# Context attention and low-rank expert block: new order of unit items, sums kept in x, and wi products placed ahead of the routing

## The diff under test

In block 2 the table UNIT_AT has other places: the output product "out2" of a unit goes from 73.3 to 98.3, the products with the values move, and so do the sums on POOL. The output products are added straight into x, where a separate accumulator was added to x at the end. PE gets filler products (hold) before the last items of the last unit and after them. In block 3 the wi halves of six hidden tiles go ahead of the second halves: four before the transposes of the routing, two between them and the spread products; the hidden tiles use six banks in place of four. The gate products start by batch. POOL's memsets wait for the routing ("hot"). The stacks wait for x by batch.

```diff
--- before.py
+++ after.py
@@ -61,10 +61,10 @@
 
 PAIRS2, UNITS2 = 8, 16
 UNIT_US = 23.5
-UNIT_AT = {"q2": 0.0, "k2": 2.1, "score2": [4.3, 5.7, 10.7, 16.4], "tails2": [12.1, 14.2], "msplit2": 17.8, "v2":
-           24.2, "turn2": 24.9, "wide2": 27.1, "exp2": [28.5, 29.9, 34.9, 38.5, 39.2, 46.3], "pv2": [37.0, 42.0, 43.4,
-           44.2, 45.6, 54.1], "sum2": {1: 40.6, 2: 42.7, 3: 54.8, 4: 55.5, 5: 57.0}, "evac2": 56.3, "den2": 59.8,
-           "att2": 68.4, "out2": 73.3}
+UNIT_AT = {"q2": 0.0, "k2": 2.8, "score2": [5.7, 14.2, 17.1, 19.2], "tails2": [8.5, 11.4], "msplit2": 21.4, "v2":
+           24.2, "turn2": 25.6, "wide2": 28.5, "exp2": [29.9, 31.3, 37.0, 41.3, 42.0, 46.3], "sum2": {1: 39.2, 2:
+           43.4, 3: 48.4, 4: 54.1, 5: 59.1}, "pv2": [39.9, 44.2, 45.6, 56.3, 57.0, 57.7], "evac2": 59.8, "den2": 62.0,
+           "att2": 74.1, "out2": 98.3}
 
 
 def unit_order():
@@ -445,7 +445,7 @@
 
         FILL = {("out", 0, 1): 3, ("out", 1, 1): 2, ("f1", 0, 0): 1, ("score", 1, 1, 0, 0): 2, ("center", 0, 2): 1}
 
-        def stack_pe_items(pe, z):
+        def stack_pe_items(pe, z, c):
             def fill(it, dst):
                 hold(pe, dst, FILL.get(it, 0))
 
@@ -562,6 +562,7 @@
                     fill(it, e_bank(slot)[:, 0:S])
                 if k == 3:
                     src = x
+                    x_is(c["x"])(pe, b)
                 elif k == 0 and not z.has(("f2", b), it):
                     src = h
                     pe.wait_ge(ln_applied, z.after("ln", ("apply", b, 3), it))
@@ -1410,10 +1411,9 @@
...
-        acc2 = carve(T)
...
@@ -1545,9 +1545,16 @@
             pe.wait_ge(s2["ready"], 3)
             does = {"q2": q2, "k2": k2, "v2": v2, "score2": score2, "tails2": tails2, "turn2": turn2, "wide2": wide2, "exp2": exp2, "pv2": pv2,
                     "den2": den2, "out2": out2}
+            last_out = ("out2", UNITS2 - 1)
+            spare = s_bank(z.use("s", last_out)[0] + 1)
+            holds = {("pv2", UNITS2 - 1, KT2 - 1): 1, ("den2", UNITS2 - 1): 1, last_out: 2}
             for it, _ in z.order:
+                if it in holds:
+                    pe.wait_ge(s_free, z.room("s", last_out, 2))
+                    hold(pe, spare, holds[it])
                 if it[0] in does:
                     does[it[0]](it)
+            hold(pe, spare, 1)
 
         def b2_act(act, c):
             z = c["stretch2"]
@@ -1681,20 +1688,16 @@
             def out2(it):
                 u = it[1]
                 slot, at = z.use("s", it)
-                if u < 2:
-                    ve.wait_ge(s2["acc"], 2)
-                else:
+                if u >= 2:
                     ve.wait_ge(s_free, z.after("s", ("out2", u - 2)))
                 ve.wait_ge(s_full, at + 1)
-                ve.tensor_tensor(cols(acc2, u % 2), s_bank(slot), cols(acc2, u % 2), ALU.add)\
-                  .then_inc(s_free, 1)
+                ve.tensor_tensor(cols(x, u % 2), s_bank(slot), cols(x, u % 2), ALU.add)\
+                  .then_inc(s_free if u < UNITS2 - 2 else x_ready, 1)
 
             x_is(c["x"])(ve, 1)
             ve.memset(nmp2[:, :, :], 0.0).then_inc(s2["ready"], 1)
             ve.memset(onesb2[:, :], 1.0).then_inc(s2["ready"], 1)
             ve.memset(ones2[:, :], 1.0).then_inc(s2["ready"], 1)
-            ve.memset(cols(acc2, 0), 0.0).then_inc(s2["acc"], 1)
-            ve.memset(cols(acc2, 1), 0.0).then_inc(s2["acc"], 1)
             ve.wait_ge(s2["loaded"], 16)
             ve.tensor_scalar(cond1[:, 0:B], condT[:, :], 1.0, None, ALU.add).then_inc(s2["gain"], 1)
             ve.wait_ge(s2["gain"], 1)
@@ -1712,9 +1715,8 @@
             for it, _ in z.order:
                 if it[0] in does:
                     does[it[0]](it)
-            for b in range(B):
-                ve.wait_ge(s_free, z.after("s", ("out2", UNITS2 - 2 + b)))
-                ve.tensor_tensor(cols(x, b), cols(x, b), cols(acc2, b), ALU.add).then_inc(x_ready, 1)
+            x_is(c["x"] + 1)(ve, 1)
+            ve.memset(cond1[:, 0:B], 0.0).then_inc(s_free, B)
 
         def b2_pool(gp, c):
             z = c["stretch2"]
@@ -1788,39 +1790,48 @@
         s3 = dict(zip(TIMES3, events))
         spent3 = [n if FIRST <= 3 <= LAST else 0 for n in TIMES3.values()]
 
+        AHEAD3 = 6
+
         def b3_pe(pe, c):
+
+            def first_half(f):
+                b, t = f // FT, f % FT
+                pe.matmul(bank(f % AHEAD3), wi3[:, P * t:P * (t + 1)], cols(xn, b), start=True, stop=False)
+
             ln_pe(pe, c["ln"], x, x_is(c["x"]))
             hold(pe, bank(7), 3)
             pe.wait_ge(s3["loaded"], 16 * LOADS3)
-            pe.wait_ge(ln_done, 2 * c["done"] + 2)
             for t in range(TT):
-                mm = pe.matmul(bank(0)[:, 8 * t:8 * t + 8], xn[:, P * t:P * (t + 1)], rw3, start=True, stop=True)
+                if t % (TT // B) == 0:
+                    pe.wait_ge(ln_done, 2 * c["done"] + t // (TT // B) + 1)
+                mm = pe.matmul(bank(6)[:, 8 * t:8 * t + 8], xn[:, P * t:P * (t + 1)], rw3, start=True, stop=True)
             mm.then_inc(s3["route_mm"], 1)
             for b in range(B):
                 pe.matmul(bank(4 + b), wa3, cols(xn, b), start=True, stop=True).then_inc(s3["low_mm"], 1)
-            hold(pe, bank(7), 1)
+            for f in range(FT):
+                first_half(f)
             pe.wait_ge(s3["hot"], 1)
             for t in range(TT):
-                tr = pe.transpose(bank(2 + t // 4)[0:8, P * (t % 4):P * (t % 4 + 1)], hot3[:, t, :], ident)
+                tr = pe.transpose(bank(6 + t // 4)[0:8, P * (t % 4):P * (t % 4 + 1)], hot3[:, t, :], ident)
             tr.then_inc(s3["turned"], 1)
             for b in range(B):
+                pe.wait_ge(s3["low"], b + 1)
+                first_half(FT + b)
                 pe.wait_ge(s3["mask"], b + 1)
                 pe.matmul(bank(6 + b), spread3[0:8, :], mask3[0:8, b * S:(b + 1) * S], start=True, stop=True)\
                   .then_inc(s3["spread_mm"], 1)
             for f in range(B * FT):
                 b, t = f // FT, f % FT
+                if f >= AHEAD3:
+                    pe.wait_ge(s3["hid"], f - AHEAD3 + 1)
+                    first_half(f)
                 pe.wait_ge(s3["masked"], b + 1)
-                if f >= 4:
-                    pe.wait_ge(s3["hid"], f - 3)
-                elif f >= 2:
-                    pe.wait_ge(s3["mask"], 2)
-                pe.matmul(bank(f % 4), wi3[:, P * t:P * (t + 1)], cols(xn, b), start=True, stop=False)
-                pe.matmul(bank(f % 4), wb3[:, P * t:P * (t + 1)], cols(masked3, b), start=False, stop=True)\
+                pe.matmul(bank(f % AHEAD3), wb3[:, P * t:P * (t + 1)], cols(masked3, b), start=False, stop=True)\
                   .then_inc(s3["hid_mm"], 1)
             for b in range(B):
                 pe.wait_ge(s3["hid"], FT * (b + 1))
                 for t in range(FT):
-                    mm = pe.matmul(bank(4 + b), wo3[:, t], hid3[:, t, b * S:(b + 1) * S], start=(t == 0),
+                    mm = pe.matmul(bank(6 + b), wo3[:, t], hid3[:, t, b * S:(b + 1) * S], start=(t == 0),
                                    stop=(t == FT - 1))
                 mm.then_inc(s3["out_mm"], 1)
 
@@ -1831,19 +1842,19 @@
                 act.activation(cols(low3, b), bank(4 + b), ACT.Copy).then_inc(s3["low"], 1)
             for b in range(B):
                 act.wait_ge(s3["turned"], 1)
-                act.activation(mask3[0:8, b * S:(b + 1) * S], bank(2 + b)[0:8, :], ACT.Copy).then_inc(s3["mask"], 1)
+                act.activation(mask3[0:8, b * S:(b + 1) * S], bank(6 + b)[0:8, :], ACT.Copy).then_inc(s3["mask"], 1)
             act.wait_ge(s3["loaded"], 16 * LOADS3)
             for f in range(B * FT):
                 b, t = f // FT, f % FT
                 act.wait_ge(s3["hid_mm"], f + 1)
-                act.activation(hid3[:, t, b * S:(b + 1) * S], bank(f % 4), ACT.Relu, bias=vec3[:, t:t + 1])\
+                act.activation(hid3[:, t, b * S:(b + 1) * S], bank(f % AHEAD3), ACT.Relu, bias=vec3[:, t:t + 1])\
                    .then_inc(s3["hid"], 1)
 
         def b3_dve(ve, c):
             ln_dve(ve, c["ln"], xn)
             ve.wait_ge(s3["loaded"], 16 * LOADS3)
             ve.wait_ge(s3["route_mm"], 1)
-            ve.tensor_tensor(route3[:, :, :], bank(0)[:, 0:64].rearrange("p (t e) -> p t e", t=TT),
+            ve.tensor_tensor(route3[:, :, :], bank(6)[:, 0:64].rearrange("p (t e) -> p t e", t=TT),
                              rb3.unsqueeze(1).broadcast_to([P, TT, 8]), ALU.add).then_inc(s3["route"], 1)
             ve.wait_ge(s3["route"], 1)
             for t in range(TT):
@@ -1876,7 +1887,7 @@
                           [rows, :, i, 2 * p:2 * p + 2, 16 * i + HD:16 * i + HD + 1], 1.0).then_inc(setup_done, 1)
             for b in range(B):
                 ve.wait_ge(s3["out_mm"], b + 1)
-                ve.scalar_tensor_tensor(cols(x, b), bank(4 + b), vec3[:, 4:5], cols(x, b), ALU.add, ALU.add)\
```

(8 more changed lines are left out.)

## The program it belongs to

```python
# block 2: x = x + _L1_xcond_ref(ctx_1024, _layernorm(x), ...): 16 heads of 64, keys = 154 context + 512 own tokens
kv_in = jnp.concatenate((x, lat), axis=-2)
q = jnp.einsum('bld,ed->ble', lat, Wq)
kv = jnp.einsum('bld,ed->ble', kv_in, Wkv)
...
w = jax.nn.softmax(logits.astype(jnp.float32), axis=-1).astype(logits.dtype)
out = jnp.einsum('bhqk,bhkd->bhqd', w, v)
return jnp.einsum('ble,de->bld', out, Wo)

# block 3: x = x + _L1_ffn_ref(_layernorm(x), ...): 8 experts, rank 4
logits = jnp.einsum('bsd,ed->bse', x, gate_W) + gate_b
top1 = jnp.argmax(jax.nn.softmax(logits, axis=-1), axis=-1)
base = jnp.einsum('bsd,fd->bsf', x, wi_W) + wi_b
for i in range(lora_A.shape[0]):
    lora = jnp.einsum('bsr,fr->bsf', jnp.einsum('bsd,rd->bsr', x, lora_A[i]), lora_B[i])
    inter = jax.nn.relu(base + lora)
    expert_out = jnp.einsum('bsf,df->bsd', inter, wo_W) + wo_b
    mask = (top1 == i).astype(x.dtype)[..., None]
    out = out + mask * expert_out
```

## Baseline

| | us |
|---|---|
| median of 3 runs | 3263.07 |
| lowest and highest run | 3258.29, 3272.04 |
| profiled execution, its own time | 3272.75 |
| its span in the trace | 3269.9 |
| PE busy | 2898.2 (89%) |
| DVE busy | 2097.7 (64%) |
| ACT busy | 1911.0 (58%) |
| POOL busy | 829.6 (25%) |
| granted TensorE clock, mean | 0.959 |

### Profiler output for the unedited kernel

How to read it: one execution, slowest core, us unless ns; L and a number is a source line. 1 busy time by engine, 2 the same in 40 slices (tenths; PEclk the granted TensorE clock), 3 DMA queues, 4 the chain that set the end, 5 groups by cost and what they waited for, 6 DMA issues and landing times.

```text
span 3269.9 us, 44850 instructions
## 1 busy us (share of the span) xinstructions
PE 2898.2 (89%) x15711; PEld 1035.8 (32%) x15711; DVE 2097.7 (64%) x3628; ACT 1911.0 (58%) x2677; POOL 829.6 (25%) x1327
## 2 busy tenths in 40 slices
PE   7999999869989898998989866989989898998978
PEld 2474433322322223232222221232323223232236
DVE  4317777548486774957668377668485775948634
ACT  5533443427667584766758534758566684766742
POOL 0003556612312222222222102212222222222211
PEclk9999999979999998999999877999999999999999
DMA  1101000001111111111111101011111111111130
GB/s 46 59 1 26 1 1 1 11 20 38 41 30 36 42 33 41 32 38 43 39 30 40 34 7 42 23 38 39 49 27 38 44 28 41 39 42 35 36 130 7
DMA packets 125513, 110.10 MB, mean 34 GB/s; under 512 B 49982, under 2 KB 116076, under 8 KB 125292
## 3 DMA queue, kind: packets, MB, share of 16 engines
q1 hardware_dynamic: 114924, 97.80, 10.1%
q10 hardware_dynamic: 10368, 9.44, 1.0%
HBM read 41.96 MB, written 0.52 MB: 13 GB/s over the span
## 4 chain that ended last, share of the span: by engine, by line
PE 68%; DVE 17%; ACT 5%; issue 4%; POOL 2%; SPq 1%; ACTq 1%; DMA 1%; DVEq 0%; POOLq 0%
PE ps L524 12%; DVE arena L812 7%; PE ps L469 7%; PE ps L498 3%; PE ps L640 3%; PE ps L655 3%; PE ps L597 3%; PE ps L541 3%; PE ps L583 2%; PE ps L1521 2%; PE ps L1509 2%; PE ps L532 2%; PE ps L572 2%; PE ps L553 2%; PE ps L1467 2%
## 5 line engine op out<-in xcount | busy, mean ns | idle before, releaser
L680 ACT ACTIVATE arena<-ps 128x1024 f32<-128x1024 f32 x960 | 934.7, 1022 | 246.6 <-PE ps L498 236.5
L812 DVE TENSOR_REDUCE arena<-ps 128x1 f32<-128x512 f32 x1536 | 965.0, 684 | 125.3 <-PE ps L469 115.7
L524 PE MATMUL ps<-arena 128*32 128x512 f32 x3840 | 504.1, 606 | 2.2 <-ACT arena L699 1.1
L469 PE MATMUL ps<-arena 49*128 49x512 bf16 x1536 | 313.3, 404 | 151.7 <-DVE arena L812 107.3
L814 DVE TENSOR_REDUCE arena<-ps 128x3 f32<-128x462 f32 (+1 forms) x576 | 305.5, 580 | 134.1 <-PE ps L476 113.6
L498 PE MATMUL ps<-arena 52*128 52x512 bf16 x1920 | 343.2, 385 | 29.8 <-DMA arena<-arena 9.4
L902 POOL TENSOR_TENSOR arena<-arena,zeros 128x16 bf16<-128x16 f32 x192 | 42.3, 220 | 1088.8 <-DVE arena L812 715.7
L469 PEld LDWEIGHTS ps<-arena 49*128 49x128 bf16 x1536 | 75.0, 93 | 548.5 <-DVE arena L812 473.7
L912 POOL TENSOR_TENSOR arena<-arena 128x512 f32<-128x512 f32 x96 | 122.1, 1272 | 387.5 <-ACT arena L712 384.3
L1579 ACT ACTIVATE arena<-ps 128x1024 f32<-128x1024 f32 x96 | 98.2, 1023 | 172.0 <-DVE ps L1664 112.8
L362 PE MATMUL ps<-consts 128*128 128x512 f32 x336 | 162.0, 607 | 23.7 <-DVE arena L2101 23.7
(11 more groups left out here) (391 smaller groups left out, 4338.3 us busy)
## 6 DMA issues: line engine op xcount, KB each, us to landing
arena<-arena SPq DMA_DIRECT2D x720, 64.0 KB
arena<-we_dram SPq DMA_DIRECT2D x24, 578.5 KB, 7.6
arena<-arena ACTq DMA_DIRECT2D x144, 64.0 KB
w<-weights_dram SPq DMA_DIRECT2D x26, 320.0 KB, 3.3
w<-weights_dram SPq DMA_DIRECT2D x13, 512.0 KB, 4.0
arena<-arena SPq DMA_DIRECT2D x384, 6.0 KB
arena<-arena SPq DMA_DIRECT2D x288, 19.2 KB
w<-weights_dram SPq DMA_DIRECT2D x39, 128.0 KB, 2.2
```

Of the source, the lines that this page charges most:

```text
L469: pe.matmul(s_bank(slot + r), qst[b][rows, idx, P * qt:P * (qt + 1)], kst[b][rows, idx, :], start=True, stop=True).then_inc(s_full, 1)
L524: mm = pe.matmul(bank(7)[32 * j:32 * j + 32, :], v, prob[:, slot, j, :], start=(g % 2 == 0 and kt == 0), stop=(a == 0 and g % 2 == 1 and k ...
L680: act.activation(prob[:, chunk_no(b, a, g, kt) % NPROB, 2 * p:2 * p + 2, :], e_bank(slot).rearrange("p (j n) -> p j n", j=2), ACT.Exp, sca ...
L812: op = ve.tensor_reduce(nmax[:, g % 2, r, n:n + 1], s_bank(slot + r), AX.X, ALU.max, negate=True)
```

## Forecast, written ahead of the run

PE was taken as busy 50.00 of 50.00 us in block 2's body, then cold or waiting behind it. Gains 1.6 + 2.8 + 5.2 + 2 - 1 = 10.6 us, taken as 10, gave 3253 us, range 3241 to 3264 us.

## Measured

| | before | after |
|---|---|---|
| median of 20 runs, us | 3272.11 | 3256.91 |
| profiled execution, its own time, us | 3272.75 | 3269.45 |
| span in the trace, us | 3269.9 | 3267.6 |

The account below looks back on a forecast made before the run.

Parts of the forecast that it names:

- body of block 2: Block 2, PE busy throughout: the new order saves one switch between kinds of product per unit, 0.1 us, 1.6 us over 16 units.
- end of block 2: Behind the last sums: fillers and one addition less end the normalization 4 us sooner; about 2.8 us reach the gate products.
- block 3, moved halves and warm PE: Block 3: six wi halves go into PE's idle time during routing, 5.2 us less; PE no longer cold at the tiles, 2 us.
- POOL's memsets: Between block 3 and the stack: memsets start after the routing, near 649 us, so the stack begins later, costing about 1 us.
- The way to the other side that was named: Block 2: denser score and exponential items leave PE waiting for a ring bank, 1 us per unit, 16 us, making it 3269 us.

## Looking back

### Why the prediction was right, and where its steps missed

The forecast was 3253 us, a gain of 10 us on the 3263 us then known. Measured were 3256.91 us against 3272.11 us, a gain of 15.2 us with an interval of 9 to 22 us; the traces show 9.75 us of it, from the start of block 2 to the first product of the next stack. The starting time had come from three runs and moved by 9 us with twenty.

The main cause is that PE no longer waits inside block 3. Before, PE stood idle there for 2.01 us until the routing on DVE was done and for 0.68 us until ACT had copied the mask, and ran a filler product of 0.86 us:

```profile
651.85 1.04 PE L1804 MATMUL ps<-consts,arena 128*8 128x128 f32 x8 [2.01 <-DVE arena L1858]
653.56 2.90 PE L1808 MATMUL ps<-arena 8*128 8x512 f32 x4 [0.68 <-ACT arena L1834]
```

With six of the eight wi halves placed there the chain is PE's own work from the gate products to the output products, without a gap. This stretch went from 27.58 to 20.61 us when nothing else was changed, and to 24.25 us in the profiled execution of the whole change. The other parts are the end of block 2 (15.31 to 12.50 us), its body (379.39 to 376.63 us), and a stack that starts on the first batch (7.71 to 6.86 us).

| part | forecast, us | traces, before less after, us |
|---|---|---|
| body of block 2 | 1.6 | 2.76 |
| end of block 2 | 2.8 | 2.81 |
| block 3, moved halves and warm PE | 5.2 + 2 | 3.33 |
| POOL's memsets | -1 | 0 |
| first product of the stack | none | 0.85 |
| sum | 10.6 | 9.75 |

That the two sums lie 0.9 us apart is in part luck: block 3 gave 3.9 us less than forecast, and the other parts together 3.0 us more.

**Block 3, forecast 5.2 us for six wi halves moved into PE's idle time, and 2 us for a warm PE.** Both terms were mis-sized. The first counted the time of the halves and not the time in which PE stood idle: 2.01 + 0.68 us, with the filler 3.55 us. The second was 3.4 us where block 3 was changed alone: before, the four spread products took 2.90 us instead of 2.10 us, and the 16 halves of the hidden tiles 16.36 us instead of 13.76 us (16 times 0.86 us), as the granted clock was 0.50 for a part of them. 3.55 and 3.4 us make the 7.0 us that were measured there, so it is luck that the forecast's 7.2 us lie close to them. Within the whole change the second term was nothing: the stretch at the low clock moved from these products to the gate, low-rank and first four wi products, which took 2.37 + 3.61 + 4.60 us instead of 1.69 + 1.82 + 3.43 us, 3.64 us more. 3.55 + 3.4 - 3.64 us are the 3.3 us that were measured.

The moved halves are not the only thing that takes the routing's wait away. POOL's memsets now start when the routing is done, which is before PE comes to the first wi half at 651.30 us:

```profile
650.50 16.08 POOL L1900 MEMSET arena<- 128x4096 bf16 x6 [17.73 <-DVE arena L1869]
```

A small cast in the routing took 2.12 us beside the memsets before, and 0.17 us without them. So the later memsets alone should take nearly all of the 2.01 us (an estimate from these rows; no run has it), and the halves alone do too: with the memsets early again the stretch kept its 20.61 us.

The granted clock tells where the low stretch lies. Windows of the changed kernel:

```profile
630.00:640.00 10.00, 9.36 (x26) 3.32 (x25) 2.04 (x4) 3.70 (x5) 2.63 (x2) 1.00 0.01 1
640.00:650.00 10.00, 9.18 (x30) 5.04 (x30) 3.49 (x28) 3.49 (x6) 0.00 (x0) 0.83 0.30 88
650.00:660.00 10.00, 10.00 (x25) 3.99 (x24) 1.03 (x3) 1.88 (x4) 9.50 (x3) 0.82 0.00 0
```

and of the kernel with the new block 3 alone:

```profile
630.00:640.00 10.00, 4.71 (x11) 1.18 (x12) 2.33 (x4) 3.13 (x5) 2.50 (x2) 0.67 0.00 0
640.00:650.00 10.00, 10.00 (x32) 5.19 (x32) 1.87 (x5) 3.72 (x6) 0.00 (x0) 0.82 0.30 90
650.00:660.00 10.00, 10.00 (x29) 4.08 (x28) 3.04 (x28) 2.26 (x4) 7.55 (x3) 1.00 0.00 0
```

With the new block 3 alone PE is slow, at 1.2 GHz (granted 0.50 from 635 to 643 us), at the end of block 2, and back at 2.4 GHz before the gate products. In the changed kernel it keeps 2.4 GHz there, then stands idle for 0.82 us for the parameter DMAs, and falls behind that:

```profile
645.32 2.37 PE L1807 MATMUL ps<-arena,xn 128*128 128x8 f32 x16 [0.82 <-DMA arena<-vec_dram]
```

In six traces PE stood idle before the gate products for 0.8 to 1.6 us, waiting for the DMAs. In the five of them with the new block 3 the clock fell 1.4 to 2.4 us after the gate products had started. In the sixth, with the new table alone, it fell only 7 us after, behind the wait for the routing, and in the kernel before it fell behind 2.0 us of that wait. In the two kernels with the new block 3 where PE did not stand idle before the gate products, it did not fall. That the wait causes the fall was not tried, and there is a rival: these two kernels had also been at the low clock until some 4 us before the gate products. The fillers are not the cause: without them this stretch stayed (22.57 us from gate to output products) and a second one came back at the end of block 2.

**The end of block 2, forecast 2.8 us.** Measured 2.81 us. The reason given, that x is ready sooner and the gate products wait for DMAs that start then, holds for the kernel after: counted from the last divisor product the DMAs start 2.1 us sooner, and PE stands idle for the last of them. It does not hold for the kernel before. There the row names a DMA, but PE was still at its own filler products until 645.20 us and the normalization of the second batch ended at 645.09 us, so these two set the start of the gate products at 645.24 us. Without the fillers at the end of block 2, 1.4 us of the gain were gone in a one-run trace; with the new table alone this way was 13.84 us, so 1.5 us came without fillers and without the saved addition. What the saved addition is worth was not measured by itself.

**The body of block 2, forecast 1.6 us from one switch between kinds of product.** This step had the wrong mechanism. The period of a unit fell from 22.62 to 22.32 us in the changed kernel, three times what was forecast. The items that became cheaper were scores and context tails that used to come for a bank of the score ring one exponential item after the score item before them, while DVE was still reducing it. With two of them moved back there, and no product added, the period was 22.77 us. The way to the other side that was named, denser items that leave PE waiting for a ring bank, was the right place with the wrong sign: from 320 to 580 us the weight loads of the scores waited for this reduction on DVE 24 times before and 11 times after. PE read as 50.00 of 50 us busy in all of these kernels: the weight loads wait, and the modelled ends of the matmuls cover it. The Trainium skill says in "Perfetto Trace Analysis", section "Identifying the Most-Contended Engine", that matmul busy time is no good measure of how near PE is to its limit; these traces agree, with 0.3 us per unit of waiting inside a share of 100%. Of the 4 us that 14 periods give, the last divisor product kept 2.76 us: a slow start took some, with two score items at 2.08 instead of 1.13 us at a low clock (the trace without fillers had no such start, and there the body took 374.51 us), and 0.9 us went in the last unit, where POOL's sums let the divisor product start 23.8 us after the value products instead of 22.9.

**POOL's memsets, forecast to cost 1 us.** They cost nothing. They ended at 668.8 us of the changed kernel's trace, its output products at 676.4 us. Starting them early made a small cast on DVE take 2.40 us instead of 0.17 us, yet gate to output products took 20.61 us either way. The Trainium skill has in "SBUF — State Buffer", section "Who interferes with whom", that a cast can take the port pair that DVE shares with GpSimd and then waits for a whole instruction of the other; the two casts fit that.

**Left out of the forecast:** the stack's first product no longer waits for the second half of x, 0.84 to 0.85 us in every trace of a kernel that had this part.

**What stays open:** the 5 us between 9.75 us in the traces and 15.2 us in the medians. Traces of kernels close to the changed one show 11.5 us (with two wi halves ahead of the transposes and not four) and 12.1 us (without the fillers), with shorter stretches at the low clock, so the profiled execution may be one of the slower; the interval of the measurement reaches down to 9 us.

### What to carry to other kernels

A PE that reads 100% busy can still wait in every unit: look at the weight loads for waits on the engine that frees the PSUM bank, compare the cost of the same item behind different neighbours, and put two other items between a product and the next one that wants its bank. Products that need nothing from a chain on another engine belong into it, but they are worth the time in which PE stood idle there (2.7 us, and a filler of 0.86 us, here) and not their own time (5.2 us); what PE's clock does comes on top, so count the same products at both clock levels. Where runs scatter more than the change is worth, compare stretches between two landmarks of the traces and not the spans.

### What the runs showed that was not expected

- In five traces a stretch at the low clock followed an idle PE of no more than 0.8 to 1.6 us before the gate products, behind a normalization in which PE was busy for most of the time (9.18 of 10 us in the changed kernel), and cost 1.95 to 3.64 us in the products that followed.
- A change of order that adds no product may cost at the start of the block: in four of the five traces with the new order, or nearly it, two or three of the first score items ran at the low clock (2.08 us instead of 1.13 us), in none of the four with the old one. In the fifth the first value products came 19.7 us after the start of the block, as with the old order, so it may be chance.
- Nine traces of nearly the same program put the last 2.57 to 2.59 ms, which none of the edits touches but for the wait at the start of the stacks, at 2568.1 to 2591.2 us.
